# Cross attention: four weighted sums of a half moved behind the next half's maxima, value units spread over the scores

### Which function is being tuned?

```python
q = query @ Wq + bq                      # (16, 64, 256)
kv = context @ Wkv + bkv                 # context (16, 1601, 256)
k, v = ...                               # 16 heads of 16
scores = jnp.einsum('bhid,bhjd->bhij', q, k) * SCALE
attn = jax.nn.softmax(scores, axis=-1)
out = jnp.einsum('bhij,bhjd->bhid', attn, v)
return out @ Wout + bout
```

### What was edited?

The steps `pv` 3 to 6 of a phase stand behind the eight `mx` (and the fill units) of the next phase, ahead of its `mt`. The value units (`chain`) stand one behind `mt` and then one behind each `st`, instead of two ahead of `mt`, one behind it and the rest behind `st` 0. VectorE's copy of the sums out of PSUM becomes a step `oc` of its own, behind `mt` and the first value unit. The last phase's sums and copy are appended at the end.

```diff
-WEIGHED_AFTER = {3: (0, 1, 2), 6: (3, 4, 5, 6)}
 def xattn_phase(b, h, fill, chain, late, between={}):
+    before = (b, h - 1) if h else (b - 1, 1)
     out, fill, late = [], list(fill), dict(late)
...
-    out += fill + chain[:2] + [("mt", b, h, 0)] + chain[2:3]
+    out += fill
+    if before[0] >= 0:
+        out += last_weighed(*before)
+    out += [("mt", b, h, 0)] + chain[:1]
+    if before[0] >= 0:
+        out.append(("oc", *before, 0))
     for g in range(7):
         out.append(("st", b, h, g))
-        if g == 0:
-            out += chain[3:]
-        out += late.get(g, [])
-        out += [("pv", b, h, u) for u in WEIGHED_AFTER.get(g, ())]
+        out += chain[1 + g:2 + g] + late.get(g, [])
+        if g == 3:
+            out += [("pv", b, h, u) for u in range(3)]
     return out
+def last_weighed(b, h):
+    return [("pv", b, h, u) for u in range(3, 7)]
...
-    return o + [("E", B - 1, 0, 0)] + [("W", T - 1, 0, u) for u in range(2)]
+    return o + last_weighed(B - 1, 1) + [("oc", B - 1, 1, 0), ("E", B - 1, 0, 0)] + [("W", T - 1, 0, u) for u in range(2)]
...
-                elif k == "pv" and u == 6:
-                    dve.wait_ge(pv_done, nth(*step))
+                elif k == "oc":
+                    dve.wait_ge(pv_done, nth("pv", b, h, 6))
```

### What does the profiler show before the change?

One profiled execution on the slowest core, in us unless ns is written; L12 is line 12 of the kernel. 1 busy time (PEld: TensorE's weight loads), 2 busy tenths in 40 slices (PEclk: granted clock), 3 DMA queues, 4 the chain that ended last, 5 costly groups with the idle time before them and its releaser, 6 DMA issues. The chain is left out here.

```text
span 1254.7 us, 32628 instructions
## 1 busy us (share of the span) xinstructions
PE 1159.7 (92%) x13923; PEld 1039.4 (83%) x13923; DVE 687.3 (55%) x1131; ACT 572.9 (46%) x965; POOL 416.8 (33%) x377
## 2 busy tenths in 40 slices
PE   4799999999999999999999999977889999989779
PEld 4789989899999999999999998866677677877568
DVE  6555745656656647637557564536655322455743
ACT  4465545555554555555555556435642232212410
POOL 5622423333433324324233232636345122123000
PEclk9899998999997999989999989979979999989889
DMA  6946665585485475565765853319512431246014
GB/s 203 200 108 156 154 128 133 122 178 136 100 199 138 88 173 139 125 140 141 157 139 125 172 120 81 81 67 265 214 72 82 145 95 43 90 146 239 3 67 181
DMA packets 62871, 167.61 MB, mean 134 GB/s; under 512 B 24920, under 2 KB 36648, under 8 KB 59656
## 3 DMA queue, kind: packets, MB, share of 16 engines
q1 hardware_dynamic: 59704, 159.35, 50.5%
q0 software_dynamic: 1872, 5.13, 1.1%
q10 hardware_dynamic: 1152, 1.05, 0.2%
HBM read 75.08 MB, written 11.05 MB: 69 GB/s over the span
## 5 line engine op out<-in xcount | busy, mean ns | idle before, releaser
L513 DVE TENSOR_REDUCE xa_mx<-xa_sc 128x2 f32<-128x804 f32 x256 | 243.4, 991 | 43.1 <-PE xa_sc L675 43.0
L466 ACT ACTIVATE xa_pt<-xa_sc 128x1024 f32<-128x1024 f32 (+1 forms) x224 | 205.7, 961 | 97.2 <-PE xa_sc L691 97.1
L691 PE MATMUL xa_sc<-xa_queries,xa_keys 104*128 104x128 f32 (+1 forms) x1664 | 221.9, 285 | 11.9 <-ACT xa_pt L466 9.7
L691 PEld LDWEIGHTS xa_sc<-xa_queries,xa_keys 104*128 104x128 f32 (+1 forms) x1664 | 204.8, 197 | 26.4 <-ACT xa_pt L466 16.2
L600 PE MATMUL xa_pj<-xa_ctx_hi,xa_wk 128*128 128x400 f32 (+1 forms) x512 | 158.4, 351 | 0.5 <-DVE xa_qst L540 0.2
L600 PE MATMUL xa_pj<-xa_wv,xa_ctx_hi 128*128 128x256 f32 (+1 forms) x832 | 155.2, 285 | 0.1
L350 POOL TENSOR_TENSOR xa_kst_lo<-xa_wk,xa_kst_hi 128x400 fp32r<-128x400 f32 x64 | 67.3, 1052 | 236.4 <-ACT xa_kst_hi L419 236.3
L675 PE MATMUL xa_sc<-xa_keys,xa_queries 96*128 96x402 f32 x512 | 135.5, 367 | 10.6 <-DMA xa_keys<-xa_kst_hi 7.5
L345 POOL TENSOR_TENSOR xa_ctx_lo<-xa_raw,xa_ctx_hi 128x1600 fp32r<-128x1600 f32 (+1 forms) x32 | 115.7, 3617 | 78.0 <-DVE xa_ctx_hi L506 75.3
L600 PEld LDWEIGHTS xa_pj<-xa_wv,xa_ctx_hi 128*128 128x128 f32 (+1 forms) x832 | 126.2, 184 | 7.8 <-issue 6.3
L702 PE MATMUL xa_op<-xa_pt,xa_values 128*32 128x64 f32 x6656 | 119.6, 234 | 0.3 <-ACT xa_pt L466 0.3
(11 more groups left out here) (344 smaller groups left out, 1742.7 us busy)
## 6 DMA issues: line engine op xcount, KB each, us to landing
xa_keys<-xa_kst_hi SPq DMA_DIRECT2D x256, 200.2 KB, 6.0
xa_keys<-xa_kst_lo SPq DMA_DIRECT2D x128, 200.2 KB, 5.4
xa_raw<-in_ctxT SPq DMA_DIRECT2D x15, 1601.0 KB, 8.9
gf_w<-in_gf_w SPq DMA_DIRECT2D x12, 1024.0 KB, 7.1
moe_ex<-in_moe_ex SPq DMA_DIRECT2D x8, 1088.0 KB, 18.0
xa_queries<-xa_qst SPq DMA_DIRECT2D x96, 32.0 KB, 4.3
moe_slots_in<-in_moe_empty SPq DMA_DIRECT2D x1, 2967.0 KB, 25.6
moe_xs<-moe_slots_in SPq DMA_DIRECT2D x23, 129.0 KB, 2.1
```

Source lines behind the costliest of these rows:

```text
L466: nc.scalar.activation(PT[ptslot(step)][0:rows, 0:nt], SC[bank(step)][0:rows, 0:nt], ACT.Exp, scale=float(D0) ** -0.5).then_inc(ex_done, 1)
L513: nc.vector.tensor_reduce(mx[:, u // 2, 2 * (u % 2):2 * (u % 2) + 2], SC[bank(step)][:, :, 0:MXN], AX.X, ALU.max).then_inc(mx_done, 1)
L691: last = mm(SC[bank(step)][0:rows, kk, a * P:(a + 1) * P], KS[:, 2 * a + h, kt * P:kt * P + rows], QS[b % 2][:, 2 * a + h, :], start=True, ...
```

### What were the times without the change?

| | |
|---|---|
| time before, median of 3 runs | 1252.45 us (1250.88 to 1260.04) |
| profiled execution, its own time | 1256.52 us |
| its span | 1254.7 us |
| PE busy | 1159.7 us (92%) |
| DVE, ACT busy | 687.3 us (55%), 572.9 us (46%) |
| PE busy from 240 to 440 us and from 440 to 640 us | 196.68 and 196.22 of 200 us each |
| granted TensorE clock in these two stretches | 0.96, 0.97 |
| one exponential (L466), mean | 961 ns, x224 |
| one maximum over two pieces (L513), mean | 991 ns, x256 |
| PE idle before L691 (scores of `st`) | 11.9 us, of it on ACT 9.7 us |

### Did it help?

The edit cost 3.0% of the run time.

The changed kernel took 1293.49 us (median of 6 runs, 1284.85 to 1306.06) against 1253.92 us (median of 6) before: ratio 1.0295, 95% interval 1.0258 to 1.0332. It is slower by 3%.

A forecast was written before the change was run, and what follows sets the result against it. The prediction took TensorE to bound the kernel where the change acts, and summed its waits as 20 + 26 - 10 = 36 us lost. It forecast 1285 us, 2.6% slower, with a range of 1264 to 1297 us.

The forecast's parts named there:

- That TensorE bounds, and only waits change: Middle of the cross attention: TensorE is busy over 98%; the change removes no work, only moves what stands behind which wait.
- The stop at a phase's end: Next maxima's scores need exponential 5's buffer at a phase's end: TensorE stands about 0.65 us, 31 times, 20 us lost.
- The stop ahead of `mt`: Four sums end before the negated maxima are ready: TensorE waits about 0.9 us, 32 times, less at output units, 26 us.
- The gain at the second halves' scores: Spread value units hide waits on copied maxima (0.26 us) and exponentials (0.37 us): 0.6 us 16 times, 10 us gained.
- The clock: TensorE's granted clock of 0.96 may rise a little as TensorE rests, giving some microseconds back.
- The strongest way to the other side: VectorE starts the next maxima earlier, TensorE's units cover the reductions, both new waits near zero, only 10 us gain: 1243 us.

### Why was the prediction right, and where its steps were not?

**The main cause, stated outright.** The cross attention runs in 32 phases, one for each half of the heads of a sequence. The change took away from the end of each phase the four weighted sums that covered its last exponentials, and put them ahead of the next phase's `mt` (the transpose of the negated maxima), in place of the two longer value units that covered VectorE's maxima. TensorE, which bounds this part, was idle 50.3 us of the cross attention instead of 20.3: 14.6 us new at the first scores for the maxima (31 stops on exponentials), 13.7 us new at `mt` (22 stops on the negated maxima), about 8 us in long stops for which the profile shows no wait, less some 4 us gained at the scores and maxima and some 2 us in idle time too small for the list of waits. The other 7 of 37 us are busy time: the same matmuls took longer at a lower mean clock, and 14 of 20 stretches at half clock began in the new stop at a phase's end. With two of the four sums put back at the phase's end and the value units back ahead of `mt`, the new stop was gone and the kernel took 1248.98 us, 0.4% less than before.

**That TensorE bounds, and only waits change.** The first half held: matmul counts are equal, and every part of the difference was found as idle time or busy time of TensorE. That only waits count did not hold, as the clock below shows.

**The stop at a phase's end, forecast as about 0.65 us, 31 times: 20 us.** The mechanism held in each of the 31 places. The forecast's rows are of weight loads, and by these it was near and a little short: 24.0 us. In the phase shown the next loads stopped 0.59 us for exponential 5, as forecast, and then 0.18 us for exponential 6, which was left out. By matmuls, whose modelled ends reach into the gap, the whole is 14.6 us.

**The stop ahead of `mt`, forecast as about 0.9 us, 32 times, less a few: 26 us.** The mechanism held and the size was too large: 22 stops, 18.0 us by weight loads (0.8 us before) and 14.3 us by matmuls (0.6 us before). The stop in the phase shown is 0.69 us and not 0.9. Of the ten places without a stop, seven have output units among the next keys, two are of the last sequence, which has other units there, and one comes behind a long stop. The forecast named the output units and hardly took anything off for them.

**The gain at the second halves' scores, forecast as 10 us.** This nearly came true by weight loads. Their waits on exponentials fell from 16.2 to 11.6 us, and the 15 stops of 0.26 us ahead of a second half's first scores, 3.9 us, are gone: 8.5 us. By matmuls' idle time the gain is 2.6 us (43 waits of 9.7 us to 32 of 7.1 us). That the same stops had been the start of seven of the eight half-clock stretches before was not in the forecast.

**The clock, forecast to rise a little as TensorE rests and to give some microseconds back.** This step failed, in sign. The clock went the other way, from a mean of 0.952 to 0.941 in the profiled executions. The new rest, short stops at a phase's end, cost clock: behind a stop of 0.22 and one of 0.45 us it stood at 0.50. Two further kernels size this. With the four sums moved and the value units left as before, the kernel took 1331.33 us, of whose 76 us more in the cross attention 50 us were longer busy time and 26 us idle. Three throwaway matmuls in the one stop at each phase's end then brought it to 1288.43 us, although they are work, and of 16 half-clock stretches that began there one was left.

**The long stops.** The forecast had no such term: 9.8 us in six stops of up to 3.0 us, against 1.6 us in two. The moved sums bring them. With the four sums moved they came in both orders of the value units, with throwaway matmuls in the other stops or without (7.8 to 16.2 us); with the sums back at the phase's end and the value units spread there was none, and with only two sums moved 2.3 us. One stands within the moved sums, four others begin 1 to 4 us behind them and the shortest 7 us behind. In the five of them of 0.5 us or more the DMA share is about 1.0 (1.00 to 1.04):

```profile
310.71 1.76 PE L711 MATMUL xa_op<-xa_pt,xa_values 128*32 128x64 f32 x109
314.83 0.30 PE L711 MATMUL xa_op<-xa_pt,xa_values 65*32 65x64 f32 x3 [2.36 <-issue]
```

```profile
312.00:316.00 4.00, 1.64 (x41) 1.22 (x30) 1.38 (x4) 0.00 (x0) 0.73 (x1) 0.90 1.01 200
```

Before, the same 112 small matmuls ran where the DMA share was low (0.19 from 416 to 420 us). One reading is that TensorE's instructions arrive late behind the transfers of keys. The traces speak for it. They record the transfers of instructions, 16 KB each on queue 8; the one by this stop, from 311 to 315 us:

```profile
q8 instruction: 1, 0.02, 2.2%
```

It ran from 311.88 to 313.28 us, and TensorE went on at 314.83. In the profiles of before, of after at 1295.32 us and of the five other kernels, all 35 stops of the cross attention that have no visible wait and last 0.3 us or more end 1.2 to 1.8 us after such a transfer has landed; each profile has 87 to 89 such transfers there, most of them without a stop. No kernel was run to test this reading, so that the late instructions are the cause is likely and not shown.

**The strongest way to the other side, that both new waits stay near zero and 1243 us come out,** failed at its first step. VectorE's chain begins with the first maxima's scores, and these themselves wait for exponential 5.

So the forecast of 1285 us was near partly by luck. The two new waits and the gain sum to some 33 us by weight loads (24.0 and 17.2, less 8.5) against the 36 us forecast: a wait at `mt` oversized by some 9 us against a stop at the phase's end undersized by 4. The forecast lacked some 8 us in long stops and 7 us of busy time at a lower clock, and on the other side that the loads wait 7 us less for VectorE's maxima (11.7 to 4.7 us): together the 39 us between the two profiled executions, to within 2 us.

The Trainium skill bears on this in "TensorE: Matmul & The Clock Gate", section "A second HAM failure mode: psum-queue depth-cycling": it tells of a bf16 kernel that goes through its PSUM banks in turn and so stops TensorE briefly and often between groups of matmuls, and whose clock gate then swings between its two levels. This case's trace agrees: the stops at a phase's end are waits for one of two PSUM buffers, and 14 of 20 half-clock stretches begin in one of them. The section "HAM oscillation — how this bites in real kernels" of the same page tells of waits of about 3 to 5 us for transfers ahead of each fall; here stops of 0.22 and 0.45 us went before the fall.

### What carries over to other kernels?

When two buffers take turns across the border of two loops, the last reader of the first loop needs cover as well: leave behind the loop's last score just so much independent work as its last exponentials take (here 0.94 us of sums), and defer only the rest. Price a new stop of a busy TensorE at its length plus the half clock that may follow it (here 15 falls on 31 stops), and read the granted clock in steps of a microsecond at the stop. Throwaway matmuls put into a stop are a quick probe: if the time falls though work was added, the clock was the cost.

### What did the runs show of the hardware that was not expected?

Adding work made a kernel faster: 93 throwaway matmuls, about 18 us of loads at 0.19 us each, took it from 1331.33 to 1288.43 us.

Half clock began behind stops as short as 0.22 us: seven of the eight stretches before begin at one among the scores of a second half. How long half clock lasts does not follow from how often TensorE stops. Before, four of these stretches lasted 10 to 14 us with TensorE busy throughout (9.00 of 9.00 us from 189 to 198 us) at a granted clock of 0.50; others were over in 3 to 4 us.

More idle time did not mean a lower clock. Take as lost clock the sum, over steps of a microsecond, of one minus the granted clock. With TensorE idle 76.3 us, most of it in one long stop per phase (1.9 us on the mean), lost clock was 23.2 us; with 46.3 us of idle time, most of it in shorter stops, it was 82.2 us.

All 35 stops of the cross attention without a visible wait, of 0.3 us or more and in seven kernels, end 1.2 to 1.8 us after a 16 KB transfer of instructions has landed.
